# Attention, LayerNorm and a quantised convolutional FFN on eight cores: vector work and one small load in other places

## The edit

- The constants of the taps (`cwb`, 64 KB in pieces of 16 bytes) are loaded after the last values and behind the first four weight loads of SyncE's queue, no longer at the start.
- The LayerNorm of attention's last tile ahead of the FFN keeps only its eviction there; its other seven steps follow one per chunk in window 0, its transpose at chunk 10.
- Scales for window 1 are prepared at chunk 20 of window 0 (diagonal and matmul in the same chunk).
- `part_max` for the first 16 hidden chunks: one piece at every second chunk from 13 to 27; before, one at each of 12 to 15 and 20 to 23. Join at 27.
- `take` per chunk: 7, 7, 7, 7, 2, 2; before, 8, 8, 8, 8, 0, 0.
- At the end of window 0 two evictions come after the row maxima's final steps, not ahead of them.

```diff
-    O("sync", lambda s: s.dma_start(
-        out=cwb_sb[:].rearrange("p (c k) -> p c k", c=h32),
-        in_=cwb_in.rearrange("(c p) k -> p c k", p=128)), (), "qc", 16)
-    cwb_ok = sc.cur("qc")
...
+    put_off = []
...
+    def load_cwb():
+        return O("sync", lambda s: s.dma_start(
+            out=cwb_sb[:].rearrange("p (c k) -> p c k", c=h32),
+            in_=cwb_in.rearrange("(c p) k -> p c k", p=128)), W(v_ok[-1]), "qc", 16)
+
+    cwb_ok = load_cwb()
...
+            if i == nA - 1 and tt == 1:
+                steps[0]()
+                put_off.extend(steps[1:])
+                continue
             for q, step in enumerate(steps):
                 step()
...
         if c in (4, 7, 10, 13):
             border_corr((c - 4) // 3)
-        if c == 4:
+        if put_off:
+            put_off.pop(0)()
+        if c == 10:
             emit_yq(*pend_yq.pop(0))
-        if c == 25:
+        if c == 20:
             got["ryw"] = (got["ryw"], sc.cur("ve"))
             got["d1"] = s_prep_a(1, pm0)
-        if c == 26:
+        if c == 20:
             got["s1"] = rows_to_all(pDf[:], last["pD"], got["d1"], pm0)
             last["pD"] = got["s1"]
...
-            if c < 4:
-                take(mm, 8)
-            elif c >= 6:
-                take(mm, 1)
+            take(mm, 7 if c < 4 else 2 if c < 6 else 1)
             m3(w1, c)
...
-            o, q = divmod(c - 12, 8)
-            if c >= 12 and q < 4:
+            o, q = ((c - 13) // 8, (c - 13) % 8 // 2) if c < 28 else (2, c - 28)
+            if c >= 28 or c >= 13 and c % 2 == 1:
                 part_max(8 * o, 8, 128 * q, 128 * q + 128,
                          (pm if o else runmax) if w1 else (pm0 if o else rm0))
-            if c == 24:
+            if c == 27:
                 join_max(w1)
...
         max_ok = sc.cur("ve")
-        step_due(2)
+        step_due(0 if first else 2)
         take(mm, 40)
         d_ok = finals_b(w1, max_ok)
+        if first:
+            step_due(2)
         take(mm, 9)
```

## The computation

```python
# per sequence: L = 2048, D = 1024, S = 4096 parameter tokens, hidden H = 4096
scores = einsum('bld,sd->bls', x, key_tokens)
g = gelu(scores, approximate=False)
a = einsum('bls,sv->blv', g / norm(g, axis=-1) * sqrt(S), value_tokens)
y = layernorm(x + a)
# bit_linear: activations rounded to int8 by the row's max, weights to {-1, 0, 1} by their mean
h = bit_linear(y, w1)                       # 1024 -> 4096
h = silu(depthwise_conv1d(h, conv_w, conv_b))   # three taps along the sequence
out = layernorm(y + bit_linear(h, w2))      # 4096 -> 1024
```

## Baseline

| | |
|---|---|
| median of 3 runs | 1938.88 us (1938.52 to 1939.99) |
| profiled execution, its time / span of the slowest core | 1937.58 us / 1935.9 us |
| busy PE / DVE / ACT / POOL | 95% / 71% / 54% / 30% |
| mean of L682 (DVE, evict) / L720 (DVE, middle tap) | 686 ns / 1113 ns |
| mean of L754 (DVE, piece of the maxima) / L800 (DVE, quantise) | 1372 ns / 2281 ns |

### One profiled run, no edit

How to read it: one execution, slowest core, us unless ns; L and a number is a source line. 1 busy time by engine, 2 the same in 40 slices (tenths; PEclk the granted TensorE clock), 3 DMA queues, 4 the chain that set the end, 5 groups by cost and what they waited for, 6 DMA issues and landing times.

```text
span 1935.9 us, 28258 instructions; the slowest of 8 cores (1928.6 to 1935.9 us)
## 1 busy us (share of the span) xinstructions
PE 1836.5 (95%) x8836; PEld 835.3 (43%) x8836; DVE 1380.8 (71%) x2040; ACT 1036.1 (54%) x1405; POOL 578.7 (30%) x602
## 2 busy tenths in 40 slices
PE   6999999999999999999986899999999999999998
PEld 2434444444444444444432344444444434444443
DVE  2228465655857676686687888888888888888892
ACT  4426354451605225051574667949588595876951
POOL 4001110101011010100350553817447173562820
PEclk9999999999999999999997999999999999999999
DMA  9983847464555546457300111111110101101012
GB/s 141 173 198 120 223 134 188 157 165 146 141 136 156 139 139 161 147 154 209 104 23 11 55 37 73 34 44 45 44 66 23 55 34 55 55 23 66 23 45 87
DMA packets 108101, 194.88 MB, mean 101 GB/s; under 512 B 20912, under 2 KB 49584, under 8 KB 106928
## 3 DMA queue, kind: packets, MB, share of 16 engines
q1 hardware_dynamic: 90416, 125.95, 22.1%
q0 software_dynamic: 17536, 67.12, 14.7%
HBM read 167.87 MB, written 50.33 MB: 113 GB/s over the span
## 4 chain that ended last, share of the span: by engine, by line
PE 59%; DVE 14%; ACT 8%; issue 8%; another core or an unknown queue 6%; DMA 3%; POOL 3%; DVEq 0%; POOLq 0%; ACTq 0%; SPq 0%
PE pA L495 18%; PE pB L893 15%; PE pA L821 15%; PE pB L672 8%; DVE X L720 3%; ACT X L698 3%; DVE X L682 2%; ACT R L749 2%; DVE Z L754 1%; POOL R L731 1%; DMA w2T_sc<-X 1%; ACT Z L710 1%; ACT R L705 1%; DVE X L913 1%
## 5 line engine op out<-in xcount | busy, mean ns | idle before, releaser
L672 PE MATMUL pB<-xT_sb,R 128*128 128x512 bf16 x2048 | 484.1, 381 | 30.5 <-DVE X L682 30.4
L821 PE MATMUL pA<-R 128*128 128x512 fp8e4 x2048 | 481.7, 381 | 4.7 <-ACT R L810 4.7
L893 PE MATMUL pB<-xT_sb,R 128*128 128x512 bf16 x2048 | 450.2, 380 | 22.2 <-DMA R<-kT 18.1
L495 PE MATMUL pA<-R 128*128 128x512 bf16 x1984 | 444.4, 380 | 2.8 <-DMA R<-v 1.9
L731 POOL TENSOR_TENSOR R<-X,R 128x512 f32<-128x512 f32 x240 | 316.0, 1319 | 279.5 <-DVE X L720 245.4
L672 PEld LDWEIGHTS pB<-xT_sb,R 128*128 128x128 fp8e4 x2048 | 197.3, 98 | 283.0 <-issue 56.3
L893 PEld LDWEIGHTS pB<-xT_sb,R 128*128 128x128 bf16 x2048 | 197.6, 98 | 266.1 <-issue 36.7
L821 PEld LDWEIGHTS pA<-R 128*128 128x128 bf16 x2048 | 200.9, 98 | 251.9 <-issue 17.0
L901 ACT ACTIVATE R<-pB 128x512 bf16<-128x512 f32 x256 | 151.7, 592 | 292.6 <-PE pB L893 292.0
L495 PEld LDWEIGHTS pA<-R 128*128 128x128 bf16 x1984 | 193.5, 98 | 235.5 <-issue 8.6
L698 ACT ACTIVATE X<-X,cwb_sb 128x512 f32<-128x512 f32 x256 | 205.7, 803 | 103.0 <-DVE X L682 97.1
(11 more groups left out here) (97 smaller groups left out, 1067.1 us busy)
## 6 DMA issues: line engine op xcount, KB each, us to landing
X<-w1T SPq DMA_DIRECT2D x128, 256.0 KB, 4.2
X<-w2T SPq DMA_DIRECT2D x128, 256.0 KB, 3.5
Z<-x POOLq DMA_DIRECT2D x32, 512.0 KB, 4.6
y_sc<-Z POOLq DMA_DIRECT2D x32, 512.0 KB, 4.0
Z<-y_sc SPq DMA_DIRECT2D x32, 512.0 KB, 3.2
out<-Z SPq DMA_DIRECT2D x32, 512.0 KB, 2.6
xT_sb<-xT POOLq DMA_DIRECT2D x8, 1024.0 KB, 12.0
R<-kT POOLq DMA_DIRECT2D x16, 512.0 KB, 37.0
```

The source lines that it names most:

```text
L495: O("tensor", lambda t: t.matmul(dst, g_sb[:, k * TA + 128 * tt:k * TA + 128 * (tt + 1)], V_sb[:, k * D + dw * h:k * D + dw * (h + 1)], st ...
L672: O("tensor", lambda t, c=c, j=j, lo=lo: t.matmul(pB[:, lo:lo + TA], W1T[:, j * H + 128 * c:j * H + 128 * (c + 1)], yqTw[:, j * TA:(j + 1) ...
L821: O("tensor", lambda t, k=k, h=h, tt=tt, pr=pr: t.matmul(pA[:, 1024 * pr + 512 * h:1024 * pr + 512 * (h + 1)], hq[:, TA * k + 128 * tt:TA ...
L893: O("tensor", lambda t, ss=ss, j=j, lo=lo: t.matmul(pB[:, lo:lo + TA], KT[:, kcol(ss, j):kcol(ss, j) + 128], xT_sb[:, j * TA:(j + 1) * TA] ...
```

## Forecast, written ahead of the run

The prediction took TensorE, busy 95% of the span, to bound the kernel. Its terms, -6.7 - 6 - 1.5 + 1.5 + 4 - 1 = -9.7 us, gave 1929 us, with a range of 1919 to 1938 us.

## Measured

Change in run time: -1.4%.

The changed kernel takes 1911.01 us (median of 4 runs, 1908.41 to 1914.48) against 1938.7 us before on the same chip: ratio 0.986, 95% interval 0.984 to 0.9879. That is 27.7 us faster; 1929 us were predicted, and the range ended at 1919 us.

A forecast was written before the change was run, and what follows sets the result against it.

The forecast's parts named there:

- the late windows: Six later windows, each losing 3.7 us to waits for VectorE: even dealing wins about 1 us in each, 6 us.
- an argument on ScalarE: Later windows: ScalarE is nearly full beside chunks 4 to 6, so not all of the 3.7 us is won.
- Window 1: Window 1, taken together with the moved evictions at the end of window 0: a gain of perhaps 1.5 us.
- The moved evictions: End of window 0: two evictions after the row maxima's final steps; with window 1, perhaps 1.5 us won together.
- The LayerNorm at the start of window 0: Start of window 0: thinning it out removes a 4.9 us wait and a half-speed chunk's 1.8 us, 6.7 us won.
- The scales prepared in one chunk: Chunk 20 of window 0: TensorE waits for the diagonal, a loss of about 1.5 us.
- The load of the tap constants: Between first and second weight loads: many descriptors cost an estimated 4 us there, against 1 us won at the start.

## Review

### Why the prediction was right in direction and far too small

The main cause: in every window behind window 0 TensorE had been waiting for VectorE to empty a PSUM bank, and even dealing of both engines' work took that wait away almost wholly, from 25.5 us in windows 1 to 7 (of 30.4 us over the run) down to 0.3 us. The stretch from window 1 to the end fell from 899.7 to 873.0 us on the slowest cores, by 26.7 us, while their whole spans fell by 25.3 us. A part came back: in windows 2 to 7 the waits for the finished row maxima at the window's end grew from 0.9 to 5.3 us in all. The gain has two halves, each measured alone: with only the second-GEMM steps dealt 7, 7, 7, 7, 2, 2 the kernel took 0.9917 of the time before (16 us), and with only the pieces of the maxima at every second chunk 0.9949 (10 us). 16 + 10 = 26 us; in the traces these two kernels are shorter from window 1 on by 15.2 and 10.6 us. So the parts add up to the 26.7 us within 1 us, and neither needs the other.

- **The term that failed** was the late windows: "about 1 us in each of six windows, not all of it, because ScalarE is nearly full beside those chunks: 6 us". Measured, each window fell from 117.6 to 113.9 us, 22.5 us in all; of the 18 us by which the forecast fell short, some 16.5 are this term. The waits had been found (3.7 us a window) and then discounted by an argument on ScalarE that no wait row bore: TensorE waited for VectorE's eviction in all of them. That ScalarE is nearly full there was a right reading, but it did not limit the gain. From chunk 6 to the last chunk of a late window (columns: stretch, length, busy us and count of PE, PEld, DVE, ACT, POOL, granted clock, DMA share, GB/s), before and then after:

```profile
1425.08:1486.61 61.53, 57.83 (x263) 25.35 (x262) 52.54 (x60) 56.38 (x69) 47.82 (x42) 1.00 0.09 35
```

```profile
1415.62:1472.76 57.14, 57.14 (x264) 25.75 (x263) 49.42 (x57) 54.41 (x68) 48.34 (x41) 1.00 0.10 38
```

  ScalarE is busy 92% of the one and 95% of the other, and TensorE has no idle time left in the second. Each window also has a stretch of 94 second-GEMM matmuls, 20.45 us long, with no hidden chunk in it, where ScalarE can catch up (busy 10 of some 21 us); that this is what absorbs its backlog is argued, not tested. The whole windows, in the same columns:

```profile
1390.30:1508.00 117.70, 113.66 (x521) 50.77 (x520) 100.50 (x113) 85.75 (x96) 59.88 (x54) 1.00 0.13 45
```

```profile
1380.60:1494.70 114.10, 113.19 (x522) 51.13 (x520) 99.64 (x113) 85.42 (x96) 61.41 (x54) 1.00 0.13 47
```

  ScalarE has the same 85 us of work in both, and TensorE's idle time goes from 4.0 to 0.9 us. The other 0.5 us fits an overlap: where nothing waits, a chunk starts 0.43 us after the two matmuls ahead of it (1475.77 to 1476.20 in the window before), though these are recorded with 0.59 us, and a wait loses the difference of 0.16 us on top of its idle time. There are six waits in this window before and one after, which makes 0.8 us; a little of it went in gaps too short to be recorded as waits. The forecast also put the first of the waits in chunks 4 to 6; it falls in chunk 9.
- **Window 1** was put, with two evictions moved at the end of window 0, at 1.5 us together. Window 1 alone gave 119.1 - 114.9 = 4.2 us: its waits for the bank, 2.5 us, went, and a transpose that stands behind the quantising waits 4.3 instead of 6.1 us. The moved evictions, not run alone, gave nothing that shows: their wait fell from 3.4 to 2.6 us, and the one for the row maxima before it rose from 14.5 to 15.3 us.
- **The LayerNorm at the start of window 0**, 6.7 us in the forecast, was sized rightly for a core that meets nothing else: with it thinned out alone, four cores take 117.0 us for window 0, where 124 us were usual. The step missed what TensorE meets next: columns for the border products, stored and loaded again only after the last attention tile, were late by 1.8 to 3.7 us on the other cores, and the clock fell behind that wait. The slowest core kept about 2 us, and the kernel took 0.9989 of the time before. In the changed kernel the same shows: 6.7 us go, and the wait for the columns (1.5 us), the slow chunk behind it (2.93 for 1.73 us) and the wait for the scales (1.9 us, the next point) take 4.6 us back, which leaves the 2.1 us by which window 0 got shorter on the slowest cores.
- **The scales prepared in one chunk**, a loss of about 1.5 us: it is a wait of 1.9 us in the changed kernel, on every core. Right.
- **The load of the tap constants**, 4 us lost against 1 us won: with it alone behind the values the kernel took 1.0003 of the time before (0.9993 to 1.0012). The mechanism was right on both sides, the sizes were not, and no row bore the 4 us: the first matmul comes 3 us earlier, and ScalarE's wait for the second weight loads gives them back.

### What to carry to other kernels

Where the profile names the same releaser (the instruction whose end ended the wait) for every wait of the bounding engine, and matmuls at hand can be dealt over the chunks in which it waits, start from the whole wait as winnable, and take something off only for what a row shows. Here 25.5 us of waits for the bank became 0.3 us, and the one rival with a row of its own, the wait for the row maxima, took some 4 us back. Look for two things per loop: chunks with no filler beside heavy vector work, and bursts of a side task that can be spaced out. When a wait on the slowest core is removed, look up what the next instructions of that engine need and when it lands, on every core: here a store and load of a few columns took most of one gain on the cores that counted, and no wait row of the kernel before had shown them.

### What the runs showed that was not expected

VectorE's middle tap (two operands in SBUF) takes up to 2.4 times as long beside a GpSimd addition (1.74 against 0.74 us). Kernel before, timeline of VectorE and GpSimd, alone in window 0 and then beside GpSimd in a late window:

```profile
928.21 0.74 DVE L720 SCALAR_TENSOR_TENSOR X<-X,cwb_sb 128x512 f32<-128x512 f32 x1
...
929.17 1.28 POOL L731 TENSOR_TENSOR R<-X,R 128x512 f32<-128x512 f32 x1 [10.45 <-DVE X L720]
...
1334.17 1.29 POOL L735 TENSOR_TENSOR R<-Z,R 128x512 f32<-128x512 f32 x1
1334.43 1.58 DVE L720 SCALAR_TENSOR_TENSOR X<-X,cwb_sb 128x512 f32<-128x512 f32 x1
```

0.74 us alone, 1.58 us when it starts 0.26 us behind a GpSimd addition that ends at 1335.46; from there to its own end at 1336.01 it has 0.55 us. Two more taps of that stretch, of 1.74 and 1.16 us, also end 0.55 and 0.56 us behind the addition that was running when they started. The eviction L682, which has one operand in PSUM, keeps its 0.68 us beside GpSimd (at 1331.91, an addition running from 1331.12 to 1332.42). The Trainium skill, "SBUF — State Buffer", section "SBUF: two separate sides", says that GpSimd and a VectorE instruction with two inputs in SBUF lock one port pair for a whole instruction, if GpSimd's reads SBUF too, and that the later one waits; these rows agree, though no run here took GpSimd away. The average of that line, 1113 ns before and 1064 ns after, is therefore a mixture, and VectorE's slack beside a chunk depends on what GpSimd does there.

Of TensorE's clock: in the kernel before, behind the wait of 4.95 us at the start of window 0, eight matmuls took 3.57 us against 1.74 us, at a granted clock of 0.50 (the lower level, 1.2 of 2.4 GHz). In the changed kernel the chunk behind the wait of 1.5 us and 64 narrow border matmuls took 2.93 us, its first part at 0.50 too. Of that kernel's cores, the five without this wait have a granted clock of 1.00 over 905 to 945 us, the three with it 0.96.
